# Moving norm statistics into the middle of an iteration and second expert weights and residual gathers to other places, in an eight-core linear-attention and expert kernel

### What does this kernel compute?

```python
x = L0_attn_x                                   # (8, 2048, 1024)
xf = layernorm(x)
v = xf @ W_write.T; gate = sigmoid(xf @ W_gate.T); beta = sigmoid(xf @ W_beta.T)
decay = -exp(A_log) * softplus(xf @ W_alpha.T + dt_bias)
rk = xf per head / its norm;  wk = rk one row earlier
# per chunk: A = inverse(I + tril(beta wk wk' * decay mask)); v = A @ (v * beta)
# scan over chunks: S = S * decay + wk' @ v_new;  o = rk @ S + attn @ v_new
x = x + (xf + (o * gate) @ W_out.T)
y = layernorm(x)
e = argmax(y @ Wr + br)                         # one of 4 experts for each row
x = x + relu(y @ We1[e] + be1[e]) @ We2[e] + be2[e]   # 1024 -> 4096 -> 1024
```

### What does the change do?

The bn_stats of the next chunk's norm (`dve_norm_sums`) and the rest of its statistics (`dve_norm`) leave the end of VectorE's iteration and stand after the gate's first operation and after the decay, in the same iteration; the second norm's statistics (`dve_ln2`) open the iteration that uses them, the dots of the router stand one place later, and ScalarE's logarithm and exponential for it come after the third squaring. The V projection of chunk 0 is made one iteration later, with a second buffer for xT. ww now fills w2[0..3] and wo fills w2[4..7]; the second weights of group 0 are fetched in two halves, as soon as the last V and the last OP are done. The gathers of x_s are issued in turn with those of x2n_s, from the ninth tile on, and VectorE waits for them in groups of four tiles. Half of TensorE's loads of expert numbers stand behind a matmul.

```diff
-        ww, wo = [w[:, 0:1024] for w in w2], [w[:, 1024:2048] for w in w2]
+        ww = [w2[k // 2][:, k % 2 * 1024:k % 2 * 1024 + 1024] for k in range(8)]
+        wo = [w2[4 + k // 2][:, k % 2 * 1024:k % 2 * 1024 + 1024] for k in range(8)]
...
         xre = take3(2, 1024)
-        xT = take3(KC, 128, BF16)
+        xT = take(2 * 1024, BF16).rearrange("p (b k i) -> p b k i", b=2, k=KC)
         vt = take3(3, 1024, BF16)
...
         d_xg = [sem("d_xg%d" % i) for i in range(NSTG)]
-        d_yg, d_rc, d_out = sem("d_yg"), sem("d_rc"), sem("d_out")
+        d_yg = [sem("d_yg%d" % i) for i in range(5)]
+        d_rc, d_out = sem("d_rc"), sem("d_out")
         v_set, v_be, v_q9, v_z, v_g, v_dec = (sem("v_set"), sem("v_be"), sem("v_q9"), sem("v_z"),
...
                     for k in range(KC):
-                        m = e.matmul(pk[b][:, 0:24], xT[:, k], wg[:, k], start=(k == 0), stop=(k == KC - 1))
+                        m = e.matmul(pk[b][:, 0:24], xT[:, ap, k], wg[:, k], start=(k == 0), stop=(k == KC - 1))
                     m.then_inc(filled[b], 1)
...
                     pe_gram(e, b_, 3)
-                if oka:
-                    if a == 0:
-                        e.wait_ge(d_ww, 128)
-                    pe_wide(e, "V", a, 0, lambda k: xT[:, k], ww)
+                if a == 1:
+                    e.wait_ge(d_ww, 128)
+                    pe_wide(e, "V", 0, 0, lambda k: xT[:, 0, k], ww)
+                    pe_wide(e, "V", 0, 1, lambda k: xT[:, 0, k], ww)
+                if oka and a:
+                    pe_wide(e, "V", a, 0, lambda k: xT[:, ap, k], ww)
...
                     pe_square(e, n, 7, 1)
-                if oka:
-                    pe_wide(e, "V", a, 1, lambda k: xT[:, k], ww)
+                if oka and a:
+                    pe_wide(e, "V", a, 1, lambda k: xT[:, ap, k], ww)
             expert = pe_route(e)
             pe_ffn(e, expert)
+
+        def pe_expert(e, expert, s):
+            first = len(nc.allocations)
+            expert.append(e.value_load(ei[0:1, s:s + 1]))
+            give_back(e, first + 1, expert[0])
...
             expert = []
-            for s in range(NT):
-                first = len(nc.allocations)
-                expert.append(e.value_load(ei[0:1, s:s + 1]))
-                give_back(e, first + 1, expert[0])
+            for s in range(NT // 2):
+                pe_expert(e, expert, s)
             e.wait_ge(v_op, 1)
...
             m.then_inc(filled[b], 1)
+            for s in range(NT // 2, NT):
+                pe_expert(e, expert, s)
             return expert
...
                     e.activation(nexpa, nexpa, AF.Exp).then_inc(a_set, 1)
+                if okn:
+                    act_square(e, n, 2)
+                if okd:
+                    act_out(e, uu[:, 0:4], flat, "U", d, 0)
+                    act_out(e, uu[:, 4:8], flat, "U", d, 1)
+                if okn:
+                    act_square(e, n, 3)
                 if okr:
...
                     e.activation(st2[:, r % 2], l2, AF.Exp, scale=-0.5).then_inc(a_r2, 1)
-                if okn:
-                    act_square(e, n, 2)
-                if okd:
-                    act_out(e, uu[:, 0:4], flat, "U", d, 0)
-                    act_out(e, uu[:, 4:8], flat, "U", d, 1)
-                if okn:
-                    act_square(e, n, 3)
                 if okd:
...
                 if oka:
-                    act_out(e, xT, flatb, "xT", a)
+                    act_out(e, xT[:, a % 2], flatb, "xT", a)
                 if okn:
...
-        def dve_norm(v, a):
+        def dve_norm_sums(v, a):
             x = xb[:, a % 2]
...
                 v.bn_stats(s6[:, h], x[:, h * 128:(h + 1) * 128])
+
+        def dve_norm(v, a):
             v.drain()
...
         def prog_vector(v):
+            dve_norm_sums(v, 0)
             dve_norm(v, 0)
...
                 if okr:
-                    dve_dot(v, r, 1)
+                    v.drain()
+                    dve_ln2(v, r)
                 if okn:
...
                 if okr:
-                    dve_dot(v, r, 2)
+                    dve_dot(v, r, 1)
                 if okn:
...
                 if okr:
-                    dve_dot(v, r, 3)
+                    dve_dot(v, r, 2)
                 if okn:
...
                 if okr:
+                    dve_dot(v, r, 3)
                     dve_x2n(v, r)
...
                     v.scalar_tensor_tensor(ex[:, a % 2], w, -1.0, w, ALU.mult, ALU.max).then_inc(v_z, 1)
+                if a + 1 < NCH:
+                    dve_norm_sums(v, a + 1)
                 if okn:
...
                                            ALU.max, ALU.add).then_inc(v_dec, 1)
+                if a + 1 < NCH:
+                    dve_norm(v, a + 1)
                 if okd:
...
                     dve_gram(v, b_, 3)
-                if oka:
+                if oka and a:
                     v.wait_ge(a_gb, a + 1)
+                if a == 1:
+                    dve_v(v, 0, 0)
+                    dve_v(v, 0, 1)
+                if oka and a:
                     dve_v(v, a, 0)
...
                     dve_r(v, n, 7)
-                if oka:
+                if oka and a:
                     dve_v(v, a, 1)
-                if okd:
-                    v.drain()
-                    dve_ln2(v, d)
-                if a + 1 < NCH:
-                    dve_norm(v, a + 1)
             dve_route(v)
...
                     m.then_inc(emptied[b], 1)
-                if g == 0:
-                    v.wait_ge(d_yg, 16 * NT)
                 for s in range(NT):
+                    if g == 0 and s % 4 == 0:
+                        v.wait_ge(d_yg[s // 4], 16 * min(4, NT - s))
                     for half in range(2):
...
                         dr["we2"].rearrange("e r d -> r e d")[r:r + 128, :, c:c + 512]).then_inc(d_w2, 16)
+
+        def pool_x2(e, s):
+            e.indirect_dma_start(out=yacc[:, s], out_offset=None, in_=x2_d[:],
+                                 in_offset=bass.IndirectOffsetOnAxis(ap=gidx[:, s:s + 1], axis=0),
+                                 bounds_check=T - 1, oob_is_err=False).then_inc(d_yg[s // 4], 16)
...
                     pool_w1(e, 0)
+                if it == NCH - 2:
+                    e.wait_ge(*is_full("V", NCH - 1, 1))
+                    for i in range(4):
+                        pool_w2(e, 0, i)
                 if okb:
...
                     pool_by_head(e, kdw[:, bp], xs[:, 0:1024], s[:, 32:40]).then_inc(g_kdw, 1)
+            e.wait_ge(*is_full("OP", NCH - 1, 1))
+            for i in range(4, 8):
+                pool_w2(e, 0, i)
             last = e.to_reg(T - 1)
...
                                      bounds_check=last, oob_is_err=False).then_inc(d_xg[s % NSTG], 16)
-                if 8 <= s < 16:
-                    pool_w2(e, 0, s - 8)
-            e.wait_ge(d_x2, 16 * NCH)
-            for s in range(NT):
+                if s == NSTG:
+                    e.wait_ge(d_x2, 16 * NCH)
+                if s >= NSTG:
+                    pool_x2(e, s - NSTG)
+            for s in range(NT - NSTG, NT):
                 if s == 15:
                     e.wait_ge(*is_full("xs", NT - 1))
-                e.indirect_dma_start(out=yacc[:, s], out_offset=None, in_=x2_d[:],
-                                     in_offset=bass.IndirectOffsetOnAxis(ap=gidx[:, s:s + 1], axis=0),
-                                     bounds_check=last, oob_is_err=False).then_inc(d_yg, 16)
+                pool_x2(e, s)
             for g in range(1, FG):
```

More of the change, by code:

```diff
@@ L667, in prog_scalar @@
                     e.activation(nexpa, nexpa, AF.Exp).then_inc(a_set, 1)
[L668 to L672, removed]
                 if okn:
@@ L679, in prog_scalar @@
                     act_square(e, n, 3)
+                if okr:
+                    e.wait_ge(v_ln2, r + 1)
+                    e.activation(l2, q2, AF.Ln)
+                    e.drain()
+                    e.activation(st2[:, r % 2], l2, AF.Exp, scale=-0.5).then_inc(a_r2, 1)
                 if okd:
```

### What did one profiled run look like?

The page is one execution under the profiler, slowest core; times in us unless marked ns, Lnnn a source line. Parts: engine busy times, 40 slices in busy tenths (PEclk is TensorE's granted clock), DMA queues, the critical chain, the costliest instruction groups (busy, mean ns, idle before and its releaser), DMA issues.

```text
span 1304.5 us, 27638 instructions; the slowest of 8 cores (1269.8 to 1304.5 us)
## 1 busy us (share of the span) xinstructions
PE 1042.8 (80%) x7792; PEld 611.4 (47%) x7792; DVE 818.4 (63%) x1945; ACT 417.8 (32%) x861; POOL 548.6 (42%) x481
## 2 busy tenths in 40 slices
PE   0677777777777777864478499999599999999997
PEld 0355555555555655652243135444254544444443
DVE  1567888778778777878421354837247474655656
ACT  1254555555555555642242002020020202111120
POOL 4576766776777777842483010111101111111104
PEclk9878888888888898978689699999799999999999
DMA  9539112221222221112399938997939999787856
GB/s 168 141 67 153 69 59 74 74 74 66 75 75 74 75 70 55 49 41 74 87 156 261 182 52 114 127 131 88 125 50 130 130 121 126 103 125 101 125 104 237
DMA packets 94613, 137.14 MB, mean 105 GB/s; under 512 B 7945, under 2 KB 74313, under 8 KB 94354
## 3 DMA queue, kind: packets, MB, share of 16 engines
q0 software_dynamic: 78064, 94.73, 46.7%
q1 hardware_dynamic: 16418, 40.65, 9.4%
HBM read 181.42 MB, written 26.89 MB: 160 GB/s over the span
## 4 chain that ended last, share of the span: by engine, by line
PE 56%; DMA 15%; DVE 13%; issue 7%; POOL 4%; DVEq 3%; ACT 2%; ACTq 0%; POOLq 0%
PE bank L587 18%; PE bank L614 12%; DMA w<-we 8%; PE bank L379 7%; PE bank L354 3%; DMA arena<-x2n_s,arena 3%; PE bank L337 2%; PE bank L362 2%; PE bank L597 2%; PE bank L344 2%; DMA arena<-x_s,arena 2%; PE bank L370 2%; DVE arena L774 2%; DMA w<-wwT 2%; DVE arena L727 2%
## 5 line engine op out<-in xcount | busy, mean ns | idle before, releaser
L587 PE MATMUL bank<-w,arena 128*128 x1216 | 292.2, 385 | 0.4 <-issue 0.2
L614 PE MATMUL bank<-w,arena 128*128 x1216 | 271.7, 381 | 1.6 <-issue 1.6
L935 DVE TENSOR_TENSOR arena<-bank,arena 128x512 f32<-128x512 f32 x304 | 209.4, 691 | 91.2 <-PE bank L614 64.0
L925 DVE TENSOR_SCALAR arena<-bank,arena 128x128 bf16<-128x128 bf16 x608 | 130.6, 277 | 210.4 <-PE bank L597 210.4
L720 ACT CAST arena<-bank 128x512 bf16<-128x512 f32 x152 | 89.1, 586 | 499.3 <-PE bank L587 499.3
L623 ACT CAST arena<-bank 128x512 bf16<-128x512 f32 (+4 forms) x416 | 205.9, 570 | 90.5 <-PE bank L337 82.1
L614 PEld LDWEIGHTS bank<-w,arena 128*128 128x128 bf16 x1216 | 116.1, 98 | 144.7 <-issue 12.8
L587 PEld LDWEIGHTS bank<-w,arena 128*128 128x128 bf16 x1216 | 114.5, 99 | 114.0 <-issue 7.8
L762 DVE TENSOR_TENSOR arena<-bank,arena 128x512 bf16<-128x512 f32 (+1 forms) x192 | 115.0, 608 | 75.9 <-PE bank L354 69.4
L1031 POOL TENSOR_TENSOR arena<-arena 128x1024 bf16<-128x1024 bf16 x80 | 162.5, 2047 | 0.0
L1042 POOL DMA_DIRECT2D w<-we x64 | 48.1, 782 | 235.4 <-PE bank L614 235.1
(11 more groups left out here) (159 smaller groups left out, 1256.0 us busy)
## 6 DMA issues: line engine op xcount, KB each, us to landing
w<-we POOLq DMA_DIRECT2D x128, 512.0 KB, 19.6
arena<-x SPq DMA_DIRECT2D x32, 512.0 KB, 5.3
x_s<-arena SPq DMA_DIRECT2D x16, 512.0 KB, 3.0
xr_s<-arena SPq DMA_DIRECT2D x16, 260.0 KB, 2.1
arena<-xr_s SPq DMA_DIRECT2D x16, 260.0 KB, 2.9
x2n_s<-arena SPq DMA_DIRECT2D x16, 256.0 KB, 2.0
w<-wwT POOLq DMA_DIRECT2D x8, 256.0 KB, 12.5
w<-woT POOLq DMA_DIRECT2D x8, 256.0 KB, 11.3
```

The lines of the kernel that those rows point to most:

```text
L587: m = e.matmul(pk[b][:, :], xsT[:, k, s * 128:(s + 1) * 128], w1[k][:, bass.ds(x, 512)], start=(k == 0), stop=(k == KC - 1))
L614: m = e.matmul(pk[b][:, :], h1T[:, s, f], w2[2 * f + half][:, bass.ds(x, 512)], start=(f == 0 and g > 0), stop=(f == 3))
L925: m = v.tensor_scalar(h1T[:, s, f], pkb[b][:, f * 128:(f + 1) * 128], b1c[:, g % 2, f, s:s + 1], 0.0, ALU.add, ALU.max)
L935: v.tensor_tensor(yacc[:, s, hd], pk[b], yacc[:, s, hd], ALU.add).then_inc(emptied[b], 1)
```

### What were the times without the change?

| what | before |
|---|---|
| timed, median (lowest to highest) of 3 | 1359.95 us (1299.3 to 1400.29) |
| profiled execution: own time, span of the slowest core | 1306.02 us, 1304.5 us |
| spans of the eight cores | 1269.8 to 1304.5 us |
| busy share of the span: PE, DVE, POOL, ACT | 80%, 63%, 42%, 32% |
| one iteration of the attention in its steady part | 33.7 us |
| chain that ended last | PE 56%, DMA 15%, DVE 13%, issue 7% |
| attention, sort and gathers, feed-forward | 0 to about 615, to 734, to 1304.5 us |

### What was expected?

It took the iterations as partly stalled on VectorE's statistics and the seven later groups as bound by TensorE. Terms of 45, 18 and 45 us sum to 108 off 1306, about 1197; predicted 1195 us, 1145 to 1255.

### What happened to the run time?

The edit cost 1.8% of the run time.

The changed kernel took 1.0176 times as long as the kernel before (95% interval 1.012 to 1.0233). The profiled executions took 1306.02 us before and 1320.7 us after. The medians of all runs, 1332.7 and 1354.66 us of four each, hold disturbed runs, in which one half of the chip ran at a lower granted clock; the ratio leaves them out.

What follows compares the result with a forecast made beforehand.

Steps and rivals of the forecast that it cites:

- the attention's iterations: At each iteration boundary, statistics ready an iteration ahead remove part of a stall: 3 us from each of 15 iterations, 45 us.
- the start: Chunk 0's V waits 21.86 us for write weights; next iteration's statistics, gates and exponentials run under that fetch: 18 us less.
- the seam: Between the halves, waits of 32.24 us for input gather and 28.32 us for residual rows shrink: 45 us of 49 less.
- The stall that was read: At each iteration boundary ScalarE waits for VectorE's norm statistics: about 5 us of a 33.7 us iteration a real stall.
- The risk: Mid-iteration statistics hold up the PSUM ring, 5 us lost in each of 16 iterations, h1 starved: about 1340 us; slower 0.03.
- VectorE is busy 167 of 210 us, about 27 us an iteration, and that work stays: In the attention's iterations, VectorE's work was taken as unchanged by the move: busy 167.17 of 210 us.
- the h1 phase: First group's h1 products, after the attention: gathers run under them in about 59 us; first y add from 734 to about 685.

### Why was the prediction wrong?

The prediction put the attention's iterations at 3 us less each (45 us in all), the start at 18 and the seam between the two halves of the kernel at 45 us less, 1195 us in all (the terms add up to 108 us, and 1306 less 108 is 1198). The kernel became 1.8% slower.

**Main cause.** The step that failed is the one on the iterations: it took VectorE's busy time as work that stays the same wherever it stands, and so had the sign of that term wrong. An iteration on core 4 went from 34.1 to 37.7 us, 56 us over the attention. The change also moved the router's three dots one place later, and so x2n, which had ended before GpSimd's mask product EM began, started 0.14 us behind it. From then on it stood blocked behind EM (4.17 us instead of 0.80 on average), and the two logits operations on three columns behind the two products that follow (1.85 and 1.73 instead of 0.22 us). The gates' exponential, ScalarE's copies and TensorE's fifth squaring hang on that list: ScalarE waited 94.3 us there in 11 iterations, 8.6 us in each (before, 7.3 us in 12). With nothing but the three dots moved in the kernel before, an iteration took 43.7 us and the whole 1420 us (one run, in which the granted clock was 0.81 in the attention, against 0.90): that move alone is enough to make the kernel slower. With GpSimd's product held until the logits were made, the changed kernel took 0.9675 times the kernel before: taking the meeting away gives more than the loss back.

**The stall that was read was real, and it went.** In the kernel before, ScalarE waited for the norm statistics at each boundary (54.3 us in 12 waits of the steady part on core 4, 6.2 at most); after the change that wait is absent and the squarings run on. With three of GpSimd's products left out, the changed kernel's iteration took 30.7 us and the whole 1227 us, though at a granted clock of 1.00 against 0.91. That is 3.4 us under the iteration before, but 1.8 of them are blocking that the kernel before had itself (the table below). An estimate that counts every microsecond of excess as lost: the iteration less the excess in that table is 31.5 us before and 29.3 to 31.6 us in the versions with the statistics moved, so the removed stall gave some 2 us at most where 3 were forecast, and the excess, 4.7 us more in the changed kernel than before, took back more than that.

**The old stall also shielded.** This was nowhere in the prediction. Durations of VectorE's operations in the middle of the attention, mean us of one on core 4 (excess is the sum, in an iteration, over the time of the same operation unblocked):

| kernel | x2n | logits 1, 2 | gates' abs(z) | one dot | excess | iteration |
|---|---|---|---|---|---|---|
| before | 0.80 | 0.22, 0.22 | 0.50 | 1.21 | 2.6 | 34.1 |
| before, dots one place later | 0.81 | 3.77, 1.77 | 1.68 | 1.21 | 8.6 | 43.7 |
| the next chunk's statistics moved, router order as before | 1.13 | 0.21, 2.72 | 1.58 | 1.80 | 7.1 | 36.4 |
| the change | 4.17 | 1.85, 1.73 | 0.18 | 1.48 | 7.3 | 37.7 |
| the change, EM held for the logits | 0.81 | 0.22, 0.22 | 3.44 | 1.48 | 4.3 | 34.9 |
| the change, EM held for logits and gates | 0.81 | 0.22, 0.22 | 0.19 | 1.77 | 5.6 | 37.2 |
| the change, three products left out | 0.83 | 0.21, 0.22 | 0.18 | 1.46 | 0.8 | 30.7 |

(The excess of the kernel before is mostly one small norm operation, 1.64 instead of 0.23 us; that of the wait for logits and gates holds 1.3 us of the layer norm and 2.5 of two small norm operations.) Before the change VectorE made the norm statistics, mostly bn_stats, which keep their 0.28 us beside a running product, just while GpSimd worked through its products of the iteration's start, and its dots kept their 1.21 us. With the statistics gone from there, the dots, and in some versions the layer norm, slid into GpSimd's busy time and grew. This fits the run with the next chunk's statistics moved and the router's order as before: it took 36.4 us against 34.1, with 4.5 us more of excess. The boundary's stall was removed and paid back in blocking.

**The risk was named with the wrong mechanism.** The prediction's way to a slower end was that statistics in mid-iteration hold up the PSUM ring, at 5 us an iteration. VectorE's own work is not what bound: it is the same 1945 instructions, the copies from PSUM kept their times (the Gram product 0.677 us before and after), and with three of GpSimd's products left out the statistics in mid-iteration went with 30.7 us. The 1340 us given for that end does not follow from its terms either: 80 us more in 16 iterations, nothing from the seam and 18 less at the start make 1368. The step "VectorE is busy 167 of 210 us, about 27 us an iteration, and that work stays" counted the instructions' own time as fixed. In this profile a blocked instruction shows as busy, so VectorE's busy time grew by 63 us over the kernel with no instruction added.

**The start** gave 12.4 us of the 18: the squarings began at 47.6 instead of 60.0 us on core 4, since the first gates and Gram products run under the fetch of the write weights.

**The seam** gave 20.8 us of the 45 on the core that ended last, and 27 to 37 us on cores 0 to 3. The second weights were there in time and no y product waited for the residual rows any more: from the first to the last y tile 47.6 us, against 68.0. What was mis-sized is the h1 phase: 66.9 us on core 4 where about 50 were assumed. On the other half of the chip it did take 48 to 53. In three kernels run on one chip the slow half was cores 0 to 3, with either order of the gathers; in two run on two other chips it was cores 4 to 7. What makes it slow stays open.

### What carries over to other kernels?

Before moving an operation of VectorE, look at what GpSimd runs at the place where it lands, not only at VectorE's load: an operation of 0.2 us can take the length of GpSimd's running product, and a tenth of a microsecond decides. Compare the mean duration of the same instruction between two traces; if it has grown with equal shapes, something held the engine up, whatever the busy share says, and the other engines' timeline at that moment shows a candidate. A stall can keep two engines out of each other's way, so ask what will run in its place once it is gone, and on a loop of this kind price the move by a run with only that move made.

### What did the runs show of the hardware?

VectorE's scalar_tensor_tensor on 128x3 elements with both tensors in SBUF took 0.22 us alone and 3.77 us behind the start of GpSimd's 3.8 us product; tensor_scalar from fp32 in SBUF to bf16 took 0.80 and 4.2 us. bn_stats (0.28 us for 128x128) and operations with one input in PSUM (0.677 us for 128x512) kept their times beside a running GpSimd product. It goes by who starts: where x2n began 0.12 us ahead, it kept its 0.81 us and GpSimd's product grew from 3.81 to 4.36. The Trainium skill's page "SBUF — State Buffer", section "Who interferes with whom", states that VectorE and GpSimd share a pair of SBUF ports, that a VectorE instruction in a two-port mode, or with two SBUF inputs beside a GpSimd instruction that reads SBUF, contends for it, and that whoever issues first holds it for the whole instruction. The traces agree, with these numbers; whether x2n ran in such a mode no run here shows.

While all eight cores gathered rows, the first group's h1 phase took 47 to 55 us on one half of the chip and 62 to 74 us on the other, in the changed kernel and five versions of it, and not always on the same half.
